# Attention kernel: judging and value products reordered in the group loop, and a reordered prologue

### What does this kernel compute?

```python
scores = jnp.einsum('bhqd,bhkd->bhqk', Q, K) / math.sqrt(d_k)
topk = max(1, int(TOPK_FACTOR * Lk))              # 800 of 1601
topk_scores, topk_idx = jax.lax.top_k(scores, topk)
sm = jax.nn.softmax(topk_scores, axis=-1)
attn = jnp.zeros_like(scores).at[b_idx, h_idx, q_idx, topk_idx].set(sm)
ctx = jnp.einsum('bhqk,bhkd->bhqd', attn, V)
...
inter = inter + mask * jax.nn.gelu(x @ W1[e] + b1[e], approximate=False)
y = inter @ Wo + bo + x
```

### What does the change do?

TensorE, in the loop: `values_of(s - 4, 1)` comes ahead of `marks(s - 3)`, and the scores of the group's first tile are made after both, at the start of their own pass and no longer at the end of the pass before. GpSimd: `judge(g - 1)` stands between the two halves of `third_step` and no longer behind `highest(g)`.

Prologue: the residual of batch 2's keys goes to the work row `y[1]` and no longer over its own context columns, so that batch 3's columns can be loaded into that buffer once the key and value products of batch 2 are done; that load stands ahead of the stores of batch 2's key rows. The preparation of batches 2 and 3, the counts and the selections are in another order on TensorE, ScalarE and VectorE, and all but one of the counts of group 2 come before the exponentials of group 0 are through.

```diff
-        kres = [arena[:, G * NK:G * NK + NK]] + [cT[SET[b]] for b in range(1, B)]
+        kres = [arena[:, G * NK:G * NK + NK], cT[1], y[1][:], cT[0]]
@@ the DMA queue's list
             def input_columns(b):
-                if b >= 2:
-                    sp.wait_ge(s_kp, b if b == 3 else b - 1)
-                    sp.wait_ge(s_vb, b if b == 3 else b - 1)
+                if b == 2:
+                    sp.wait_ge(s_k, 1)
+                    sp.wait_ge(s_vb, 1)
+                elif b == 3:
+                    sp.wait_ge(s_k, 3)
+                    sp.wait_ge(s_vb, 3)
...
             query_rows(2)
+            input_columns(3)
             key_rows(2)
-            input_columns(3)
@@ GpSimd
                 first_step(g, 0)
                 first_step(g, 1)
-                if 1 <= g <= 2:
-                    key_remainder(g + 1)
-                    search_starts(g + 1)
                 after_first(g)
                 if g == 0:
                     search_starts(1)
+                elif g <= 2:
+                    key_remainder(g + 1)
+                    search_starts(g + 1)
+                if g == 2:
+                    judge(0)
...
                 third_step(g, 0)
+                if g >= 2:
+                    judge(g - 1)
                 third_step(g, 1)
                 highest(g)
-                if g >= 1:
-                    judge(g - 1)
@@ ScalarE, prologue
             key_second(1)
+            input_T(2)
             counts(0, 1, 1)
-            input_T(2)
             counts(0, 2, 0)
             counts(0, 2, 1)
+            counts(1, 0, 0)
+            counts(1, 0, 1)
             key_first(2)
             score_deviation(2)
-
-            counts(1, 0, 0)
-            key_second(2)
-            counts(1, 0, 1)
             input_deviation(3)
             counts(1, 1, 0)
+            key_second(2)
             input_T(3)
             counts(1, 1, 1)
             counts(1, 2, 0)
             counts(1, 2, 1)
+
+            counts(2, 0, 0)
+            count(2, 0, 2)
             key_first(3)
             score_deviation(3)
-
-            for s in range(3, NG):
+            count(2, 0, 3)
+            counts(2, 1, 0)
+            key_second(3)
+            counts(2, 1, 1)
+            counts(2, 2, 0)
+            mask(0, 1)
+            exps(0, 0, 3)
+            mask(0, 2)
+            exps(0, 3, 6)
+            mask(0, 3)
+            exps(0, 6, 9)
+            count(2, 2, 2)
+            exps(0, 9, 12)
+            count(2, 2, 3)
+            exps(0, 12, 14)
+            copy_parts(0, 0)
+            heads_out(0, 0)
+
+            for s in range(4, NG):
@@ TensorE, prologue
+            input_T(2)
             moments(2)
-            input_T(2)
+            queries(2)
+            scores(1, 1)
             values(2, 0, 8, s_va)
             moments_by_k(2)
-            queries(2)
-            scores(1, 1)
+            scores(1, 2)
             covariance(2)
             values(2, 8, KC, s_vb)
             spread(2)
-            scores(1, 2)
+            scores(1, 3)
             variance(2)
-            scores(1, 3)
             keys(2)
 
+            scores(2, 0)
+            input_T(3)
             moments(3)
-            input_T(3)
-            scores(2, 0)
+            queries(3)
             moments_by_k(3)
-            queries(3)
+            scores(2, 1)
             values(3, 0, 8, s_va)
-            scores(2, 1)
             covariance(3)
-            values(3, 8, KC, s_vb)
             spread(3)
             scores(2, 2)
+            values(3, 8, KC, s_vb)
             variance(3)
             keys(3)
             scores(2, 3)
-            scores(3, 0)
@@ TensorE, loop
             for s in range(3, NG):
-                marks(s - 3)
                 if s >= 4:
                     values_of(s - 4, 1)
+                marks(s - 3)
+                scores(s, 0)
                 exps(s - 3, 0, 3)
...
                 exps(s - 3, 12, 14)
                 add_parts(s - 3, 0)
-                if s + 1 < NG:
-                    scores(s + 1, 0)
@@ VectorE, prologue (batch 3 and group 0)
             copy_variance(2)
-            evict(1, 3)
+            x_statistics(3)
+
+            select(0, 0)
+            norm_x(3)
             key_residual(2)
-
-            select(0, 0)
             candidates(0)
...
+            dve.wait_ge(s_kp, 3)
+            select(0, 1)
             copy_values(3, 8, KC, s_vb, s_vbc)
+            copy_variance(3)
+            evict(2, 2)
+            candidates(1)
             select(0, 2)
-            copy_spread(3)
+            key_residual(3)
+            evict(2, 3)
             candidates(2)
-            evict(2, 2)
-            copy_variance(3)
             select(0, 3)
             candidates(3)
-            evict(2, 3)
             order(0)
-            key_residual(3)
```

More of the change, by code:

```diff
@@ L929, in _ @@
             counts(1, 2, 1)
+            counts(2, 0, 0)
+            count(2, 0, 2)
             key_first(3)
             score_deviation(3)
-            for s in range(3, NG):
+            count(2, 0, 3)
[16 more added lines that the diff above has]
+            for s in range(4, NG):
                 counts(s - 1, 0, 0)
-                if s == 3:
-                    key_second(3)
                 counts(s - 1, 0, 1)
-                if s >= 4:
-                    copy_parts(s - 4, 1)
+                copy_parts(s - 4, 1)
                 mask(s - 3, 1)
@@ L947, in _ @@
                 mask(s - 3, 3)
-                if s >= 4:
-                    heads_out(s - 4, 1)
+                heads_out(s - 4, 1)
                 count(s - 1, 1, 3)
@@ L1795, in _ @@
             copy_moments(2)
+            scale_queries(2)
+            evict(1, 1)
             copy_values(2, 0, 8, s_va, s_vac)
             copy_moments_by_k(2)
-            scale_queries(2)
-            evict(1, 1)
+            evict(1, 2)
             mask_covariance(2)
@@ L1802, in _ @@
             copy_spread(2)
-            evict(1, 2)
+            evict(1, 3)
             copy_variance(2)
-            evict(1, 3)
+            x_statistics(3)
+            select(0, 0)
+            norm_x(3)
             key_residual(2)
-            select(0, 0)
             candidates(0)
[L1810 to L1813, removed]
+            evict(2, 0)
             copy_moments(3)
-            evict(2, 0)
+            scale_queries(3)
             copy_moments_by_k(3)
-            scale_queries(3)
-            copy_values(3, 0, 8, s_va, s_vac)
             evict(2, 1)
             mask_covariance(3)
+            copy_values(3, 0, 8, s_va, s_vac)
+            copy_spread(3)
+            dve.wait_ge(s_kp, 3)
+            select(0, 1)
             copy_values(3, 8, KC, s_vb, s_vbc)
+            copy_variance(3)
+            evict(2, 2)
+            candidates(1)
             select(0, 2)
-            copy_spread(3)
+            key_residual(3)
+            evict(2, 3)
             candidates(2)
-            evict(2, 2)
-            copy_variance(3)
             select(0, 3)
             candidates(3)
-            evict(2, 3)
             order(0)
-            key_residual(3)
             dve.drain()
```

### What did one profiled run look like?

One profiled execution on the slowest core, in us unless ns is written; L12 is line 12 of the kernel. 1 busy time (PEld: TensorE's weight loads), 2 busy tenths in 40 slices (PEclk: granted clock), 3 DMA queues, 4 the chain that ended last, 5 costly groups with the idle time before them and its releaser, 6 DMA issues.

```text
span 1348.2 us, 21251 instructions
## 1 busy us (share of the span) xinstructions
PE 886.7 (66%) x6008; PEld 557.3 (41%) x6008; DVE 1068.1 (79%) x3227; ACT 1018.8 (76%) x1484; POOL 560.6 (42%) x1540
## 2 busy tenths in 40 slices
PE   6764466676666666667666666666666566586897
PEld 5542233343333343334433433334333333354576
DVE  4577788888888888888888888888888888978223
ACT  1563688888888889998888888888888888861410
POOL 3342444444444444444444444444444444454102
PEclk8677566656666666665666565656666666566899
DMA  5352111111111111111111011111111111210000
GB/s 174 103 155 39 46 17 17 13 13 18 17 17 17 17 18 17 17 17 17 17 17 17 10 17 18 17 15 12 17 18 17 17 18 17 65 18 9 7 1 16
DMA packets 74046, 37.35 MB, mean 28 GB/s; under 512 B 44661, under 2 KB 67242, under 8 KB 73906
## 3 DMA queue, kind: packets, MB, share of 16 engines
q1 hardware_dynamic: 73906, 35.81, 14.0%
HBM read 27.92 MB, written 7.87 MB: 27 GB/s over the span
## 4 chain that ended last, share of the span: by engine, by line
issue 48%; POOLq 20%; POOL 19%; PE 7%; DVE 3%; ACT 1%; DMA 1%; DVEq 1%; SPq 0%; ACTq 0%
POOL trial L606 8%; POOLq L585 4%; PE ps L1236 3%; POOLq L597 2%; POOLq L643 2%; POOL reach L648 2%; POOLq L636 2%; POOL trial L634 1%; POOL gain L619 1%; POOLq L645 1%; POOLq L631 1%; POOLq L626 1%; POOLq L629 1%; PE ps L1060 1%; POOLq L612 1%
## 5 line engine op out<-in xcount | busy, mean ns | idle before, releaser
L841 ACT ACTIVATE signs<-arena,trial 128x1601 int8<-128x1601 f32 x384 | 624.9, 1633 | 15.3 <-DVE arena L1740 13.8
L1104 PE MATMUL ps<-qst,kst 74*128 74x256 bf16 (+1 forms) x832 | 307.5, 378 | 144.5 <-ACT drop L864 117.5
L1107 PE MATMUL ps<-ident_b,drop 128*128 128x128 bf16 (+1 forms) x1664 | 311.6, 289 | 0.0
L1547 DVE MAX8 cand<-y 128x8 f32<-128x228 f32 (+1 forms) x896 | 279.8, 383 | 11.9 <-issue 0.9
L1740 DVE TENSOR_SCALAR_CACHE_REDUCE arena<-ps,shift 128x1601 f32<-128x1601 f32 x128 | 241.1, 1883 | 39.4 <-PE ps L1158 31.7
L854 ACT ACTIVATE arena<-ps 128x512 f32<-128x512 f32 (+1 forms) x448 | 224.9, 569 | 44.7 <-PE ps L1107 44.5
L1541 DVE SCALAR_TENSOR_TENSOR y<-arena,reach 128x1601 f32<-128x1601 f32 x128 | 241.3, 1885 | 4.6
L1107 PEld LDWEIGHTS ps<-ident_b,drop 128*128 128x128 bf16 (+1 forms) x1664 | 224.5, 135 | 42.9
L1158 PE MATMUL ps<-kst,qst 72*128 72x512 bf16 (+1 forms) x512 | 169.0, 475 | 61.8 <-DVE arena L1740 47.4
L1104 PEld LDWEIGHTS ps<-qst,kst 74*128 74x128 bf16 (+1 forms) x832 | 110.8, 133 | 203.9 <-issue 110.5
L1122 PE MATMUL ps<-arena,V_all 128*9 128x256 f32 (+1 forms) x1664 | 190.5, 543 | 0.0
(11 more groups left out here) (217 smaller groups left out, 1160.1 us busy)
## 6 DMA issues: line engine op xcount, KB each, us to landing
kst<-k_parts SPq DMA_DIRECT2D x192, 75.0 KB
k_parts<-arena SPq DMA_DIRECT2D x12, 400.2 KB, 3.3
arena<-in_ctxT SPq DMA_DIRECT2D x4, 800.5 KB, 6.3
arena<-in_ctx SPq DMA_DIRECT2D x4, 768.0 KB
qst<-q_parts SPq DMA_DIRECT2D x192, 12.0 KB
qst<-tops SPq DMA_DIRECT2D x128, 0.5 KB
q_parts<-drop SPq DMA_DIRECT2D x27, 64.0 KB, 1.6
V_all<-in_W SPq DMA_DIRECT2D x1, 1536.0 KB
```

The source lines that it names most:

```text
L841: act.activation(signs[:, k, :], S_at(g, k), ACT.Sign, bias=trial[:, col(t)], scale=-1.0, accum_out=sgn[r % 2][:, col(t)]).then_inc(s_cnt[ ...
L1104: pe.matmul(ps_x(x)[0:m, q:q + L], kst[0:3 * PART + 2, n % HR, c * P:c * P + m], qst[0:3 * PART + 2, n % HR, :], start=True, stop=False)
L1107: mm = pe.matmul(ps_x(x)[0:m, q + t * P:q + t * P + P], drop[h * QT + t][:, c * P:c * P + m], ident_b[:], start=False, stop=(t == QT - 1))
L1547: dve.max(cand[:, k, 8 * i:8 * i + 8], y[k % 2][:, i * SEG:e])
```

### How long did it take before?

| | |
|---|---|
| Median of 3 runs | 1356.32 us (1346.28 to 1356.86) |
| Profiled execution, its own time | 1350.09 us |
| Its span | 1348.2 us |
| Busy: VectorE (DVE) | 1068.1 us, 79% |
| Busy: ScalarE (ACT) | 1018.8 us, 76% |
| Busy: TensorE (PE) | 886.7 us, 66% |
| Busy: GpSimd (POOL) | 560.6 us, 42% |
| `copy_parts` of half 1 in two successive passes starts at | 611.51 and 647.43 us: a pass of 35.92 us |
| ScalarE busy, 320 to 480 us | 138.28 of 160 us |
| VectorE busy, 320 to 480 us | 137.26 of 160 us |

### What was predicted before the run?

The prediction took VectorE, at about 32.4 us a pass, to become the limit. 84 us from the loop and 14 from the prologue made 98 us off 1354: 1256 us, between 1230 and 1292.

### What happened to the run time?

The kernel now needs 8.5% less time.

The changed kernel took 1238.48 us (median of 4 runs, 1234.78 to 1239.55) against 1354.13 us before (median of 4, 1346.28 to 1356.86): a ratio of 0.915, 95% interval 0.910 to 0.920. That is 115.7 us less, where 98 us less had been forecast.

A forecast was written before the change was run, and what follows sets the result against it.

The forecast's parts named there:

- The chain at the turn of a pass: Loop: order ends on VectorE at 635.4, GpSimd judges only from 640.8; after the change, judging starts at about 635.5.
- ScalarE's wait of 4.1 us: Loop: TensorE holds the value product behind the verdicts, so ScalarE idles 4.1 us before copying it; afterwards no time lost.
- VectorE as the new limit: Loop: VectorE needs about 32.4 us a pass, ScalarE about 31.5, so VectorE becomes the limit.
- The term of the loop: Loop: each pass falls by 3.3 us at best, 3.0 taken; over 28 turns 84 us.
- The term of the prologue: Prologue: first mask 15 to 20 us sooner, some 4 us given back by the first exponentials; 14 us taken.
- The fear of a slower kernel: Loop: TensorE at lower clock holds up VectorE's copies by 4.5 us or more a pass; about 1375 us, chance 0.02.

### Why was the prediction right, and where its sizes were off?

The kernel went from 1354.1 to 1238.5 us; 1256 had been forecast, with 1230 to 1292 as range: 84 us less from the loop and 14 from the prologue. **The main cause is the earlier judging.** With that alone moved, and nothing else, the kernel before went from 1348.95 to 1253.44 us, a ratio of 0.928, and its pass from 35.6 to 32.1 us. That is 95.5 us; the new prologue alone gives 18.6.

- *The chain at the turn of a pass was named rightly.* The prediction put the length of the pass down to judging that starts late. Order, which finds the threshold, ended on VectorE at 635.4 us, and GpSimd began to judge at 640.8, behind a step that waited for the last count and behind the highest scores. TensorE could then add up the verdicts only at 643.6 and VectorE idled for them until 644.0. After the change judging begins when order ends, and VectorE's waits for other engines, 3.3 us a pass before (46.9 and 16.3 us in 680 us), are gone from the trace.
- *Which of the two edits of the loop does it was not said, and one of them is not needed.* The prediction laid ScalarE's wait of 4.1 us to the value product standing behind the verdicts. With TensorE's order alone changed, that wait went, but a wait of 2.7 us for VectorE's cuts took its place, and the kernel took 1317.9 us. With both edits of the loop it took 1253.8 us, the same as with judging alone. The verdicts were the cause of the wait; the product behind them was only its place. An earlier product alone does little for ScalarE, because its next mask needs cuts that VectorE makes after it has read the verdicts. The changed kernel without TensorE's new order was not tried; judging alone and the prologue alone make 114.1 of the 115.7 us, which leaves little for it.
- *VectorE as the new limit held.* It was forecast to need 32.4 us for a pass, and the pass is 32.1 to 32.2. 1.08 us of idle work a pass on VectorE made a pass 0.94 us longer and the kernel about 29 us slower than the changed kernel. 0.94 us on ScalarE changed the time by 1.6 us, within the noise, though ScalarE is busy 97% of the pass and VectorE 95%. VectorE's other 5% are short gaps behind its own drains; no wait for another engine is among them, and nearly none of the work added to it fitted into them.
- *The term of the loop was sized too small.* 3.3 us a pass was taken as the most that could be had, and 3.0 as likely, for fear of a lower clock of TensorE and of verdicts that meet their reader closely; 28 turns made 84 us. The 3.3 us were VectorE's waits for other engines, and they went whole. With judging alone the pass fell by 3.44 us over the 28 turns, 96 us, and the kernel by 95.5 us. The clock was not lower: 0.663 of full speed on average against 0.646 before, and 0.62 to 0.64 in stretches of 160 us between 320 and 960 us, where it had been 0.59 to 0.62. The verdicts are ready 1.1 us before VectorE comes for them, although judging took 4.2 us and not the 2.7 us forecast.
- *The term of the prologue came near by two errors that offset each other.* 14 us was forecast: a first mask 15 to 20 us sooner, less 4 us given back by a first pass with fewer counts. With the new prologue alone the kernel took 1330.4 us against 1349.0, 18.6 us less. The mask gained less than forecast: ScalarE's first mask came 11.4 us sooner (149.06 to 137.63), in the changed kernel 14.4 us, and 11.7 us on the average of all traces with either prologue. The 4 us were not given back but gained: from the first mask to the copy of the first value product the kernel before takes 23.6 us and the one with the new prologue 19.4 us. So the copy came 15.6 us sooner (172.61 to 157.01), and the 28 passes behind it took 991 us where they had taken 996. ScalarE's waits for batch 3's keys (14.3 us) and for the store of its key rows (10.7 us) are gone; in the changed kernel a wait of 12.3 us for trial levels is new. GpSimd computes those levels behind the judging of the first group, which waits for order. Which part of the prologue's edits gives the 18.6 us, the earlier load or the new order of the counts, was not tried.
- *The fear of a slower kernel did not come true.* The prediction feared that the first scores, made behind value product and verdicts, would hold up VectorE by 4.5 us or more a pass, and named about 1375 us for it. (With the 1 us lost a turn that it states, and its 14 us from the prologue, the sum is 1368; with 4.5 less 3.3 us a turn it is 1374.) TensorE makes these scores at the lower of its clock levels, 0.5 of full speed, and they end at 644.9 us; VectorE needs them only after its mask, which ends at about 647.7.

### What carries over to other kernels?

When two engines are nearly full and the pass is still longer than either needs, follow the wait at the turn back to where the result that all wait for is started, and look at what stands ahead of that start in its engine's list: here the late start of a judging of 2.7 us, on an engine that is 42% busy, cost 3.4 us in each pass. The engine that shows the longest wait (ScalarE, 4.1 us) need not be the one whose order has to change. Which engine is then the limit is told by adding work to each and timing it, not by the busy shares: the one at 97% had room for 0.94 us a pass, the one at 95% for almost none.

### What did the runs show of the hardware?

GpSimd operations on 4 columns, which take 0.20 us elsewhere, took 1.6 to 1.7 us at two places of nearly each pass, and this is what made judging 4.2 us long in the changed kernel, where it took 2.7 us in the kernel before. The lines of both engines in the changed kernel at such a place:

```profile
640.51 1.88 DVE L1559 SCALAR_TENSOR_TENSOR y<-arena,reach 128x1601 f32<-128x1601 f32 x1
640.77 1.67 POOL L669 TENSOR_TENSOR early<-early,full 128x4 f32<-128x4 f32 x1
```

VectorE's operation reads the scores, which lie in SBUF, twice, as both of its inputs. GpSimd's operation starts 0.26 us after it and ends at 642.44, just after VectorE's ends at 642.39. In the passes between 320 and 960 us, the 19 judgings whose last but one step began inside that operation of VectorE all took 1.65 to 1.68 us for it, and the 18 last steps of the highest scores that began inside another such operation took 1.62 or 1.63 us. The earlier steps of the same judging ran from 638.60 to 640.63, beside VectorE's copy out of PSUM, and took 0.20 to 0.25 us each. The Trainium skill, on its page "SBUF — State Buffer", section "Who interferes with whom", says that a VectorE instruction with two inputs in SBUF contends with a GpSimd instruction that reads SBUF, and that the one that comes second is blocked until the first ends. This trace agrees: 1.67 us where 0.20 us was needed. In the changed kernel it cost no time, since 1.1 us were left before VectorE read the verdicts.

The kernel before had the same collision, ahead of its late judging:

```profile
637.38 1.88 DVE L1541 SCALAR_TENSOR_TENSOR y<-arena,reach 128x1601 f32<-128x1601 f32 x1
```

```profile
637.53 2.27 POOL L648 TENSOR_SCALAR reach<-f_up,unit,trial 128x1 f32<-128x1 f32 x2 [0.17 <-issue]
```

This pair of steps took 0.67 us in the half before (from 631.57), and 2.27 us here. In each of the 18 passes between 320 and 960 us one step between the last count and the judging took 1.4 to 2.0 us, where such steps take 0.2 to 0.4 us. So some 1.6 of the 5.4 us from the end of order to the start of judging were this collision, and the place of the judging in the list was the rest. How much of a pass it cost by itself no run shows.
